# Starting every engine's loop bodies at an instruction page

**Profiler page.** The page is one execution under the profiler, slowest core; times in us unless marked ns, Lnnn a source line. Parts: engine busy times, 40 slices in busy tenths (PEclk is TensorE's granted clock), DMA queues, the critical chain, the costliest instruction groups (busy, mean ns, idle before and its releaser), DMA issues.

```text
span 3301.4 us, 73754 instructions
## 1 busy us (share of the span) xinstructions
PE 3090.7 (94%) x22957; PEld 2856.8 (87%) x22957; DVE 2781.8 (84%) x7868; ACT 2065.1 (63%) x3831; POOL 1394.3 (42%) x1166
## 2 busy tenths in 40 slices
PE   6996999999999999999999999999999999999998
PEld 6896898888889888888898888888898888888897
DVE  5786898888889888888889888888898888888894
ACT  5664666566666666666566666666666666665664
POOL 0004544444444444444444444444444444444430
PEclk9997999999999999999999999999999999999999
DMA  8886876666666666666676666666676666666650
GB/s 253 248 243 208 283 229 209 212 214 214 216 223 226 210 216 211 216 207 212 216 230 213 217 208 213 211 211 214 221 230 216 208 216 215 215 206 214 223 172 14
DMA packets 247925, 704.21 MB, mean 213 GB/s; under 512 B 41115, under 2 KB 74803, under 8 KB 247355
## 3 DMA queue, kind: packets, MB, share of 16 engines
q0 software_dynamic: 165888, 604.05, 56.4%
q1 hardware_dynamic: 81851, 98.46, 9.7%
HBM read 647.54 MB, written 54.87 MB: 213 GB/s over the span
## 4 chain that ended last, share of the span: by engine, by line
PE 80%; issue 7%; ACT 5%; DVE 4%; SPq 3%; DMA 2%; DVEq 0%; ACTq 0%; POOL 0%; POOLq 0%
PE ps L975 22%; PE ps L990 21%; PE ps L1006 19%; PE ps L947 11%; DVE samp L695 2%; ACT moe L489 2%; PE ps L1047 2%; SPq L274 1%; DMA sets<-small 1%; PE ps L960 1%; PE ps L1059 1%; PE ps L902 1%; ACT h_hi L501 1%; ACT moe L504 1%; DVE moe L733 0%
## 5 line engine op out<-in xcount | busy, mean ns | idle before, releaser
L371 POOL DMA_INDIRECT work<-table,set_a x576 | 688.5, 1195 | 1106.6 <-DVE samp L695 767.4
L371 POOL DMA_INDIRECT work<-table,set_b x576 | 703.4, 1221 | 697.1 <-DVE samp L695 586.5
L535 ACT ACTIVATE sT_hi<-ps 128x512 fp32r<-128x512 f32 x576 | 344.5, 598 | 934.7 <-PE ps L947 934.7
L975 PE MATMUL ps<-cw,sT_hi 128*128 128x256 f32 x4608 | 882.6, 288 | 8.2 <-ACT sT_lo L462 8.2
L695 DVE SCALAR_TENSOR_TENSOR samp<-work,set_a,samp 128x256 f32<-128x256 f32 x1728 | 726.1, 479 | 157.9 <-issue 91.9
L975 PEld LDWEIGHTS ps<-cw,sT_hi 128*128 128x128 f32 x4608 | 755.1, 193 | 49.2 <-ACT sT_lo L462 10.8
L990 PE MATMUL ps<-tnT_hi,big 128*128 128x512 f32 x2048 | 790.7, 427 | 1.8 <-ACT moe L504 1.8
L1006 PE MATMUL ps<-big,h_hi 128*128 128x256 f32 x4096 | 746.4, 280 | 6.1 <-DVE moe L733 6.0
L695 DVE SCALAR_TENSOR_TENSOR samp<-work,set_b,samp 128x256 f32<-128x256 f32 x1728 | 717.9, 478 | 9.4 <-ACT samp L456 6.9
L975 PE MATMUL ps<-cw,sT_lo 128*128 128x256 f32 x2304 | 657.4, 285 | 0.0
L1006 PEld LDWEIGHTS ps<-big,h_hi 128*128 128x128 f32 x4096 | 637.8, 188 | 15.6 <-issue 5.4
(11 more groups left out here) (114 smaller groups left out, 3332.9 us busy)
## 6 DMA issues: line engine op xcount, KB each, us to landing
table<-work SPq DMA_DIRECT2D x128, 256.0 KB, 4.2
work<-in_x SPq DMA_DIRECT2D x32, 512.0 KB, 4.9
xc<-in_x SPq DMA_DIRECT2D x32, 512.0 KB, 5.6
out<-moe SPq DMA_DIRECT2D x64, 256.0 KB, 2.7
work<-table,set_a POOLq DMA_INDIRECT x576, 5.2
work<-table,set_b POOLq DMA_INDIRECT x576, 5.4
moe<-in_w SPq DMA_DIRECT2D x2, 2048.0 KB, 9.7
sets<-small SPq DMA_DIRECT2D x32, 90.0 KB
```

The source lines that it names most:

```text
L371: pool.indirect_dma_start(out=work[:, n % SLOTS, :], out_offset=None, in_=table_first if first else table_flat, in_offset=bass.IndirectOff ...
L535: act.activation(sT_hi[:, m % 2, :, :, :].rearrange("p q k n -> p (q k n)"), bank(m % 2), ACT.Copy).then_inc(s_shi, 1)
L975: ins = pe.matmul(ps[:, 2 + j // 2, (j % 2) * C:(j % 2 + 1) * C], h[:, m % 2, q, k, :], cw[:, t, k, part * C:(part + 1) * C], start=False, ...
```

**Old kernel.**

| what | before |
|---|---|
| time, median of 3 runs (range) | 3302.91 us (3300.4 to 3308.41) |
| the profiled execution's own time | 3303.34 us |
| its span | 3301.4 us |
| busy: TensorE matmul / VectorE / ScalarE / GpSimd | 3090.7 (94%) / 2781.8 (84%) / 2065.1 (63%) / 1394.3 (42%) us |
| mean granted TensorE clock, of full speed | 0.97 |
| VectorE idle before L695, until ScalarE's samp L456 | 69.8 us, 34 times |
| TensorE idle before L947, until VectorE's L695 | 140.4 us, 40 times |
| stretch 1076 to 1088 us: TensorE busy, granted clock | 7.75 of 12 us, 0.72 |
| stretch 1090 to 1165 us: TensorE busy, granted clock | 74.64 of 75 us, 1.00 |
| packets of the instruction queue q14 (8 KB each) from 300 to 3300 us | 159 |
| packets of the instruction queue q8 (16 KB each) from 300 to 3300 us | 14 |

**Reference program.**

```python
x = x + _L0_conv_ref(_ln_c(x), conv_weight, conv_bias, offset_w, offset_b)
t = _to_tokens(x)                      # 16384 tokens of 256 channels
t = t + _L0_ffn_ref(_ln_t(t), router_w, w1, b1, w2, b2)
x = _from_tokens(t, x)
...
def _deform_conv(x, offset, weight, bias):      # 9 taps, each blended from 4 gathered corners
    for dy, dx in ((0, 0), (0, 1), (1, 0), (1, 1)):
        ...
        w = jnp.where(dy == 1, wy1, 1.0 - wy1) * jnp.where(dx == 1, wx1, 1.0 - wx1)
        vals = jax.vmap(gather_one)(xf, idx)
        sampled = sampled + vals * (w * valid)[:, None]
    out = jnp.einsum('bckhw,ock->bohw', sampled, weight.reshape(weight.shape[0], C, KK))
    return out + bias[None, :, None, None]
...
def _moe(tokens, router_w, w1, b1, w2, b2):
    probs = jax.nn.softmax(tokens @ router_w.T, axis=-1)
    rw, re = jax.lax.top_k(probs, 2)
    rw = rw / jnp.maximum(rw.sum(-1, keepdims=True), 1e-12)
    combine = jnp.zeros((N, E), tokens.dtype).at[jnp.arange(N)[:, None], re].set(rw)
    out = tokens
    for e in range(E):
        h = jax.nn.gelu(tokens @ w1[e] + b1[e], approximate=False)
        out = out + combine[:, e:e + 1] * (h @ w2[e] + b2[e])
    return out
```

**Change tried.** All loops of all engines are made with an argument that gives slot 0 as the place of the loop's first instruction in its instruction page. What stands in front of the loop is filled up until the first instruction falls there. The instructions in the bodies and all else stay as they are.

```diff
--- before.py
+++ after.py
@@ -160,6 +160,10 @@
 
         s_apart = {e.engine: sem(f"s_apart_{n}") for n, e in (("pool", nc.gpsimd), ("dve", nc.vector), ("pe", nc.tensor))}
 
+        def turned(e, first, end):
+
+            return nc.Fori(first, end, engines=(e.engine,), head_slot={e.engine: 0})
+
         block = ctx.enter_context(nc.Block())
 
         def after(e, s, v):
@@ -297,7 +301,7 @@
             sp.wait_ge(s_cwhi, 5)
             sp.wait_ge(s_cwlo, 5)
             sp.dma_start(stage_e, w1).then_inc(s_stage, 16)
-            with sp.Fori(A_PEEL // 2, G // 2 - 1) as two:
+            with turned(sp, A_PEEL // 2, G // 2 - 1) as two:
                 for q in range(2):
                     phase_a(2 * two + q, q)
 
@@ -331,7 +335,7 @@
 
             phase_b(0, True, False, False, True)
             phase_b(1, True, True, False, True)
-            with sp.Fori(2, G - 1) as i:
+            with turned(sp, 2, G - 1) as i:
                 phase_b(i, True, True, True, True)
             phase_b(G - 1, True, True, True, False)
             phase_b(G, False, True, True, False)
@@ -375,7 +379,7 @@
                     ).then_inc(s_gath[n % SLOTS], 16)
 
             gathers(0, True)
-            with pool.Fori(1, G) as i:
+            with turned(pool, 1, G) as i:
                 gathers(i, False)
 
 
@@ -434,7 +438,7 @@
                 if i == O_LAG:
                     act.wait_ge(s_bias, 16 * 5)
                 phase_a(i, i % 2)
-            with act.Fori(A_PEEL // 2, G // 2) as two:
+            with turned(act, A_PEEL // 2, G // 2) as two:
                 for q in range(2):
                     phase_a(2 * two + q, q)
             for i in range(G, A_OPEN):
@@ -549,7 +553,7 @@
             phase_b(0, True, False, False, True, True)
             phase_b(1, True, True, False, True)
             phase_b(2, True, True, True, True)
-            with act.Fori(3, G - 1) as i:
+            with turned(act, 3, G - 1) as i:
                 phase_b(i, True, True, True, True)
             phase_b(G - 1, True, True, True, False)
             phase_b(G, False, True, True, False)
@@ -662,7 +666,7 @@
                 if 3 <= i < 6:
                     weights_low(i - 1)
                 phase_a(i, i % 2)
-            with dve.Fori(A_PEEL // 2, G // 2) as two:
+            with turned(dve, A_PEEL // 2, G // 2) as two:
                 for q in range(2):
                     phase_a(2 * two + q, q)
             def experts_low(n):
@@ -868,7 +872,7 @@
             phase_b(0, True, False, False, True)
             dve.wait_ge(s_set, 16 * G)
             phase_b(1, True, True, False)
-            with dve.Fori(2, G) as i:
+            with turned(dve, 2, G) as i:
                 phase_b(i, True, True, True)
             phase_b(G, False, True, True)
             phase_b(G + 1, False, False, True)
@@ -931,7 +935,7 @@
                     pe.wait_ge(s_zero, ZEROS)
                     pe.wait_ge(s_cwlo, 1)
                 phase_a(i, i % 2)
-            with pe.Fori(A_PEEL // 2, G // 2) as two:
+            with turned(pe, A_PEEL // 2, G // 2) as two:
                 for q in range(2):
                     phase_a(2 * two + q, q)
             for i in range(G, A_OPEN):
@@ -1086,7 +1090,7 @@
             pe.wait_ge(s_elo, 2)
             pe.wait_ge(s_b2, 1)
             phase_b(1, True, True, False)
-            with pe.Fori(2, G) as i:
+            with turned(pe, 2, G) as i:
                 phase_b(i, True, True, True)
             phase_b(G, False, True, True)
             phase_b(G + 1, False, False, True)
```

**Outcome.** Run time went down by 5.2%.

| | before | after |
|---|---|---|
| time, median (range), 4 runs each on one chip | 3301.65 us (3295.72 to 3308.41) | 3131.57 us (3130.31 to 3132.23) |
| ratio, 95% interval | | 0.9484 [0.9465, 0.9503] |
| span of the profiled execution | 3301.4 us | 3128.5 us |
| mean granted TensorE clock | 0.97 | 0.99 |
| TensorE matmul busy | 3090.7 us | 3031.6 us |

The change adds four lines, so a line of before stands four higher now: L695 is L699, L947 is L951, L733 is L737.

What follows compares the result with a forecast made beforehand. TensorE was taken to bound the second stage except at VectorE's loop returns. Removing 2.8 us of stop and 2.3 us of slowed matmuls, x 30 = 153 us, gave 3152 us, range 3110 to 3225 us.

Steps and rivals of the forecast that it cites:

- first stop: At VectorE's loop return, 2.14 us idle ahead of its first blend, read as fetching the loop's first page; forecast to stay.
- if VectorE's body now fits what is kept: Extra outside the sum: VectorE's idle time ahead of its first blend at each return goes too, another 30 us.
- second stop: VectorE's 3.18 us idle after two instructions, read as fetching the page behind; 2.8 us per group, forecast to go.
- fallen clock: TensorE's matmuls run slower after its 4.25 us idle at each return; about 2.3 us more, forecast to be regained.
- The releaser by name: ScalarE's L456, named as releaser of VectorE's 2.14 us wait at the return; taken for chance, as it works one pair ahead.
- TensorE's own branch: TensorE's code seems to stay loaded (14 packets of q8 in 3000 us), so its branch should hide no stop.
- The filling and the first stage's loops: Filling in front of the loops costs a few us once; the first stage's short loops gain about as much.
- The slower case: Another engine's body, ScalarE's above all, straddles one page more and stops some 3 us every return; near 3335 us; slower: 0.03.

**Why the prediction was right, and which step of it failed.**

**The cause.** The gain comes from one loop, VectorE's over the groups, and from the instructions no longer being loaded again in each round. With that loop alone moved to a page's beginning the kernel took 3128.3 us, and with everything moved but VectorE's loops 3310.9 us, against 3302 to 3307 us before and 3131.6 us for the full change. A round of this loop took 93.2 us before and 87.2 us after; over its 29 returns that is 175.1 us, as much as the whole gain. The body is 349 instructions long, its branch and its register instructions included. Instruction packets of this engine are 8 KB, and the loads follow each other every 128 instructions: before the change they go out when VectorE has run about 1, 5, 10, 142 and 269 instructions of the body. The head stood a handful of instructions ahead of the end of such a piece of 128, so the body touched four pieces and a fifth was loaded ahead; at the branch the head was gone. From slot 0 it touches three. With the head at slot 32 (ending at 381, under 3 x 128 = 384) the kernel took 3132.0 us with nothing loaded in the loop; at slot 40 (ending at 389) 3199.8 us with five packets per group. Three pieces touched and one ahead stay loaded, a fifth pushes the head out.

The Trainium skill ("Runtime: NRT & Kernel Launch", section "Instruction fetch mechanics") gives 512 instructions for most engines, refilled in blocks of 256, two of them kept, and says that a taken branch to a target outside that window waits for a load. The wait at the branch agrees with this trace (2.14 us, with a packet at that moment), and 512 agrees with four pieces of 128. The block of 256 does not agree for VectorE: from slot 60 the body would end at 409, inside two blocks, and yet it was loaded anew in every group. The measurement decides.

**That the time would fall, and by about 5%: right.** The forecast was 3152 us in a range of 3110 to 3225; 3131.6 us were measured. That it came within 20 us is in part luck, since two errors of opposite sign met in it (below). The reading behind it held: the stop of 3.18 us that came two blends after the branch was the load of the piece behind the head. This is shown by the head at slots 60 and 104, where the piece behind is still loaded anew in every round, 10 to 18 instructions after the branch, but 68 and 24 instructions stand in front of it: that stop was gone in both, and the kernels took 3178.3 and 3178.6 us.

**"The first stop stays, because the branch still leaves for a page that isn't there": this step failed.** After the change the page is there, and the first stop of 2.1 us is gone too. The forecast had left TensorE about 1 us of waiting for it in every round. I had named its end only as an extra ("if VectorE's body now fits what is kept", worth another 30 us), outside the sum, and had not counted the body against the packets. The row needed for it was on the page: 159 packets of q14 in 3000 us are five 8 KB packets per group, more than a body of about 340 instructions needs, so it was being loaded whole each time.

**The size of the terms.** The 29 rounds from the first return of VectorE's loop to its last show them. With the head at slot 60, where the first stop is left and the second is not:

| 29 rounds | before | head at slot 60 | full change |
|---|---|---|---|
| time | 2702.6 us | 2574.6 us | 2527.5 us |
| TensorE without a matmul | 129.0 us | 46.4 us | 10.5 us |
| TensorE matmul busy | 2573.6 us | 2528.2 us | 2517.0 us |
| returns after which the granted clock fell to half | 29 | 2 | 0 |

The second stop had been summed up as (2.8 + 2.3) x 30 = 153 us; it is worth 128.0 us here (129.0 us by the kernels' times). Its waiting was right: 82.6 us, 2.8 us a round. (The 91.9 us over 33 times that it came from were 29 second stops, 2.7 us each, and four first stops that the profile had put down to "issue" too.) The fallen clock was put too high: it gave back 45.4 us, 1.6 us a round and not 2.3. I had taken for all returns one of the nine after which the clock stayed down longest. At the next one the same matmuls of L990 took 2.27 us and those of L975 2.09, and the four transposes 0.65 us instead of 1.11. (At the return that was read, the rows add up to 2.5 us and not to 2.3: 1.16 for L990, 0.90 for L975, 0.46 for L947.) The first stop, whose end was put at 30 us and left out of the sum, is worth 47.1 us: 35.9 us of TensorE's waiting, 1.2 us a round, and 11.2 us of matmul time, for which there was no term. Half clock at two returns explains 4.7 us of these 11.2; the rest stays open. So the forecast had about 24 us too much and 47 us too little; they cancel in part, and 170 us were measured against 151 forecast.

**The releaser by name.** The profile put the first stop down to ScalarE's first corner. That was chance, as I had said: the same ScalarE instruction still scales the first corner after the change, and the stop is gone at all 29 returns. At four of them the profile had called it "issue" even before. A stop at a loop's return that carries some engine's name is worth checking against the instruction packets of that moment.

**TensorE's own branch and the other engines.** They hide nothing: with VectorE's loop alone moved, TensorE no longer waits for the blends in the loop at all. The queue of 16 KB packets, which I take for TensorE's, loads 11 from 300 to 3100 us before and 14 after, and in both none from about 520 us to past 3050 us: its body stays loaded. The filling and the first stage's loops, expected to balance at a few us, are too small to tell apart: everything outside the 29 rounds takes 598.8 us before, 601.0 after the full change and 595.4 with VectorE's group loop alone moved, and all loops but VectorE's moved gave 1.0014 [1.0002, 1.0025]. The slower case, another engine pushed over one piece more, did not come.

**What to carry to other kernels.**

When an engine stands idle at every return of a loop on "issue", or on a releaser that finished long ago, look for instruction packets there and count them per round: packets in every round mean that the body is not kept. Count the body's instructions in the trace and not in the source (349 here, not 340), add the slot of the head, and see how many pieces of 128 it touches; on VectorE three stayed loaded and four did not. If the body is too long for that, placing the head so that some instructions stand before the next piece (24 were enough here) still saves most: 129 us, where the full change is worth 170. The end counts too: with 88 instructions before the next piece, but the last piece entered only 5 instructions ahead of the branch, it saved 104 us.

**What the runs showed of the hardware that was not expected.**

- What VectorE keeps and loads goes by pieces of 128 instructions (8 KB), with one loaded ahead; the packets of the other instruction queue are 16 KB. Moving a head by eight slots, from 32 to 40, cost 67.8 us.
- A loop that enters a further piece just ahead of its branch is worse than one that entered it earlier: 3199.8 us from slot 40 against 3178.3 from slot 60. That the load ahead holds up the head's is read from the packets' times; it was not isolated.
- A gap of about 1 us in TensorE's work left the clock at its full 2.4 GHz: with the head at slot 60, six matmuls of L994 took 1.39 us behind a gap of 1.02 us. At 27 of its 29 returns the gap was 0.96 to 1.80 us and the granted clock stayed; at the other two it was 1.98 and 3.40 us and the clock fell. Before, the gaps were 3.4 to 5.6 us and it fell at all 29: behind the gap of 4.25 us the same six matmuls took 2.56 us instead of 1.40, with 0.50 of the clock granted from 1082 to 1087 us, the level of 1.2 GHz.
- 24 instructions, some 5 us of VectorE's work, hide the load of the next piece: 3178.6 us from slot 104 against 3178.3 from slot 60 with 68.
